# Ten products of a tile of ones at TensorE's start; the first loads and the masks of graphs 4 to 15 rearranged; layer 3 of the last two graphs taken one by one

## What was changed

TensorE's program begins with ten `spin`s between which the mask of group 0 and the rows (biases) are spread. The weight `w0` and `vecs` go to SyncE's queue, `w0` first; `XT` and `ADJ` of group 0 become two transfers; the masks of groups 1 to 3 are broadcast by DMA as integers and turned into floats on GpSimd. In layer 3 the pair (14, 16) becomes (14, 15) and (15, 16). GpSimd's `root_norm` becomes `root` and `shift_mean`. The program orders of all engines change.

```diff
+THIRD = [(0, 4), (4, 8), (8, 12), (12, 14), (14, 15), (15, 16)]
-FIRST_ON_POOL = ODD_A
+FIRST_ON_POOL = SUM_A
...
+        def by_vector(i, a):
+            return a < Q if i < 2 else i == 3 and a == GRAPHS - 1
...
         def _(sp):
-            load_part(0, XT, ADJ)
-            load_part(0, X, X)
-            load_part(0, ADJT, ADJT)
+            sp.dma_start(w0[:, :], w0_d).then_inc(s_w0, 16)
+            load_part(XT)
+            load_part(ADJ)
             sp.dma_start(matrices[:, 0:4 * P], ...)
+            load_part(X)
             sp.dma_start(staging[:, 0:U_IH_CONV * P], conv_d).then_inc(s_conv_w, 16)
+            load_part(ADJT)
+            sp.dma_start(vecs[:, :], vecs_d).then_inc(s_vecs, 16)
...
             load(1)
+            load_mask(1)      # mask_d[:, g * W:(g + 1) * W].broadcast_to((P, W)), 256 KB
             sp.dma_start(staging[:, U_IH_CONV * P:U_SUM * P], gates_d)
             load(2)
+            load_mask(2)
-            sp.wait_ge(s_mask_bits, 1)
             load(3)
+            load_mask(3)
...
         def _(pe):
+            def spin():
+                pe.wait_ge(s_warm, 1)
+                pe.matmul(ps_n[:, 0:P], y[:, 0:P], y[:, P:2 * P], start=True, stop=True)
...
-            interp(0, 2); interp(2, 4); scores(0, 2); spread_mask(0); scores(2, 4); spread_mask(1); turn_prob(0, 2)
-            spread_mask(2); attend(0, 2); turn_prob(2, 4); spread_rows(); attend(2, 4); spread_mask(3); aggregate(0, 2)
-            aggregate(2, 4); weigh1(0, 2); weigh1(2, 4); interp(4, 8); scores(4, 8); centred_weights(); turn_x2(0)
-            interp(8, 12); conv1(0); scores(8, 12); message(0); turn_prob(4, 8); taps(0, 0, 4); attend(4, 8); turn_v(0)
+            spin(); spin(); spin(); spin(); spin(); spin(); spin(); spread_mask(); spin(); spread_rows(); spin()
+            interp(0, 2); spin(); interp(2, 4); scores(0, 2); scores(2, 4); turn_prob(0, 2); attend(0, 2)
+            turn_prob(2, 4); attend(2, 4); aggregate(0, 2); aggregate(2, 4); weigh1(0, 2); weigh1(2, 4); interp(4, 8)
+            scores(4, 8); centred_weights(); turn_prob(4, 8); turn_x2(0); attend(4, 8); interp(8, 12); conv1(0)
...
-            gates_x(14, 16); gates_nmp(14, 16); gates_conv(14, 16); turn_y(12, 14); weigh3(12, 14); turn_y(14, 16)
-            weigh3(14, 16); aggregate3(12, 14); aggregate3(14, 16)
+            gates_conv(14, 16); weigh3(12, 14); turn_y(12, 14); turn_y(14, 15); turn_y(15, 16); weigh3(14, 15)
+            weigh3(15, 16); aggregate3(12, 14); aggregate3(14, 15); aggregate3(15, 16)
...
         def _(act):
-                act.dma_start(w0[:, :], w0_d).then_inc(s_w0, 16)
-                act.dma_start(mask_row, mask_d).then_inc(s_mask_in, 16)
+                act.dma_start(mask_row, mask_d[:, 0:W]).then_inc(s_mask_in, 16)
                 act.dma_start(rows_in[:, :], rows_d).then_inc(s_rows_in, 16)
-                act.dma_start(vecs[:, :], vecs_d).then_inc(s_vecs, 16)
...
-            fetch(); take_inter(0, 2); take_mask(0); take_inter(2, 4); exps(0, 2); take_probT(0, 2); exps(2, 4)
-            take_probT(2, 4); take_mask(1); take_mask(2); take_rows(); high_parts(CONV1); high_parts(EVEN_A)
+            fetch(); take_mask(); take_inter(0, 2); take_inter(2, 4); exps(0, 2); take_probT(0, 2); exps(2, 4)
+            take_probT(2, 4); high_parts(CONV1); high_parts(EVEN_A); take_rows(); take_agg(0, 2); take_agg(2, 4)
...
         def _(dve):
+            def warm():
+                dve.memset(y[:, 0:2 * P], 1.0).then_inc(s_warm, 1)
...
-                dve.wait_ge(s_mask, mid(b))                      # in logits
+                if a < Q:
+                    dve.wait_ge(s_mask, 1)
+                else:
+                    dve.wait_ge(s_mask_far, mid(b) - 1)
...
-            masked_keys(); logits(0, 2); logits(2, 4); residual0(0, 2); residual0(2, 4); moments(0, 0, 2)
-            moments(0, 2, 4); norm0(0, 2); norm0(2, 4); residual1(0, 2); residual1(2, 4); moments(1, 0, 2)
-            centre_matrix(); moments(1, 2, 4); norm1(0, 2); norm1(2, 4); low_parts(CONV1); low_parts(EVEN_A)
-            low_parts(EVEN_B); low_x2T(0); logits(4, 8); low_h1(0); take_emb(0); sum_h1(0); bias_msg(0); logits(8, 12)
+            warm(); masked_keys(); logits(0, 2); logits(2, 4); residual0(0, 2); residual0(2, 4); moments(0, 0, 2)
+            centre_matrix(); moments(0, 2, 4); norm0(0, 2); norm0(2, 4); low_parts(CONV1); residual1(0, 2)
+            residual1(2, 4); moments(1, 0, 2); moments(1, 2, 4); logits(4, 8); norm1(0, 2); norm1(2, 4)
+            low_parts(EVEN_A); low_parts(EVEN_B); low_parts(ODD_A); low_parts(ODD_B); low_x2T(0); residual0(4, 8)
...
+            residual3(12, 14); relu3(14, 15); relu3(15, 16); moments3(12, 14); residual3(14, 15); residual3(15, 16)
+            moments3(14, 15); moments3(15, 16); moments(3, 12, 14); moments(3, 14, 15); moments(3, 15, 16)
+            norm3(15, 16)
...
         def _(pool):
+            def expand_mask(g):
+                pool.wait_ge(s_masks_in[g], 16)
+                pool.tensor_scalar(mask_add[:, g * W:(g + 1) * W], mask_ints(g), 0, MASKED, ALU.is_equal, ALU.mult).then_inc(s_mask_far, 1)
...
-            clear(); affine_forms(); root_norm(0, 0, 2); root_norm(0, 2, 4); bias_x1(0, 2); bias_x1(2, 4)
-            tap_sums(SUM_A); tap_sums(SUM_B); root_norm(1, 0, 2); root_norm(1, 2, 4); distance_rows(0); low_parts(ODD_A)
+            clear(); root(0, 0, 2); root(0, 2, 4); bias_x1(0, 2); bias_x1(2, 4); affine_forms(); root(1, 0, 2)
+            root(1, 2, 4); expand_mask(1); tap_sums(SUM_A); expand_mask(2); tap_sums(SUM_B); low_parts(SUM_A)
...
-            root_norm(2, 12, 14); scale_bias3(12, 14); root_norm(2, 14, 16); scale_bias3(14, 16); root_norm(3, 12, 14)
-            root_norm(3, 14, 16)
+            shift_mean(2, 12, 14); root(2, 14, 15); root(2, 15, 16); scale_bias3(14, 15); scale_bias3(15, 16)
+            shift_mean(2, 14, 15); shift_mean(2, 15, 16); root(3, 12, 14); shift_mean(3, 12, 14); root(3, 14, 15)
+            shift_mean(3, 14, 15); root(3, 15, 16)
```

More of the change, by code:

```diff
@@ L68, in mid, with third @@
     return max(0, -(-q // Q))
+def third(q):
+    return sum(a < q for a, _ in THIRD)
 def back(q):
@@ L220, in four_gnn_layers @@
         s_in = [sem(f"s_in{g}") for g in range(GROUPS)]
-        s_first_scores, s_first_x, s_first_adjt = sem("s_first_scores"), sem("s_first_x"), sem("s_first_adjt")
-        s_first = {XT: s_first_scores, ADJ: s_first_scores, X: s_first_x, ADJT: s_first_adjt}
+        s_first = {kind: sem(f"s_first_{name}") for kind, name in ((X, "x"), (XT, "xt"), (ADJ, "adj"), (ADJT, "adjt"))}
         s_mask_in, s_rows_in, s_w_se = sem("s_mask_in"), sem("s_rows_in"), sem("s_w_se")
+        s_masks_in = [sem(f"s_masks_in{g}") for g in range(GROUPS)]
+        s_mask_far, s_warm = sem("s_mask_far"), sem("s_warm")
         s_one_row, s_mask_bits, s_maskps, s_rowsps = sem("s_one_row"), sem("s_mask_bits"), sem("s_maskps"), sem("s_rowsps")
@@ L277, in pieces_to, with shifts_to @@
         def pieces_to(i, q):
-            return front(q) if i < 2 else back(q)
+            return front(q) if i < 2 else third(q)
+        def by_vector(i, a):
+            return a < Q if i < 2 else i == 3 and a == GRAPHS - 1
+        def shifts_to(i, q):
+            pieces = FRONT if i < 2 else THIRD
+            return sum(a < q and not by_vector(i, a) for a, _ in pieces)
         def slot(i, q):
@@ L387, in split_product, with spread_mask @@
                 return pe.matmul(ps, wl, hi, start=False, stop=stop)
[L389 to L394, removed]
+            def spin():
+                pe.wait_ge(s_warm, 1)
+                pe.matmul(ps_n[:, 0:P], y[:, 0:P], y[:, P:2 * P], start=True, stop=True)
+            def spread_mask():
+                pe.wait_ge(s_one_row, 1)
+                pe.wait_ge(s_mask_bits, 1)
+                pe.matmul(ps_2[:, :], one_row[:, :], mask_bits, start=True, stop=True).then_inc(s_maskps, 1)
             def spread_rows():
@@ L400, in spread_rows @@
                 pe.wait_ge(s_mask, 1)
-                pe.matmul(mask_bank(0)[:, 0:3 * P + SE], one_row[:, :].bitcast(F32), rows_in[:, :], start=True, stop=True).then_inc(s_rowsps, 1)
+                pe.matmul(ps_2[:, 0:3 * P + SE], one_row[:, :].bitcast(F32), rows_in[:, :], start=True, stop=True).then_inc(s_rowsps, 1)
             def interp(a, b):
@@ L597, in turn_y @@
                 pe.wait_ge(s_y, back(b))
-                if a == LAST[0]:
-                    pe.wait_ge(s_gr, back(b))
+                if a >= LAST[0]:
+                    pe.wait_ge(s_gr, back(b) if a == LAST[0] else back(LAST[0]))
                 else:
-                    free(pe, s_relu3, back(earlier(turn_bank, BACK, a)))
+                    free(pe, s_relu3, third(earlier(turn_bank, THIRD, a)))
                 for q in range(a, b):
@@ L608, in weigh3 @@
                 pe.wait_ge(s_y, back(b))
-                if a == LAST[0]:
-                    pe.wait_ge(s_gz, back(b))
+                if a >= LAST[0]:
```

(70 more changed lines are left out.)

124 lines of the change are left out of this document (54 added, 70 removed).

## What the kernel has to compute

```python
def attention(x, mask, adj, W):               # layer 0
    s = einsum('bsd,btd->bst', x @ W, x) * adj
    return softmax(where(mask[:, None, :], s, -1e30)) @ x

def graph_conv(x, adj, weight, bias):         # layer 1
    return adj @ (x @ weight) + bias

def conv_and_messages(x, adj):                # layer 2: a GRU cell
    h = relu(bn1(conv1d_1(x)))
    x_conv = relu(bn2(conv1d_17(h)) + x)      # 17 taps, 128 x 128 each
    s = x @ w_se.T + b_se                     # 3 features
    A = exp(-squared_distance(s, s)) * adj
    x_nmp = A @ relu(x @ w_msg.T + b_msg)
    r, z, n = gates(concat(x_conv, x_nmp) @ w_ih.T, x @ w_hh.T)
    return (1 - z) * n + z * x

def degree_conv(x, adj, W, b):                # layer 3
    d = adj.sum(-1) ** -0.5
    return relu((adj * d[:, :, None] * d[:, None, :]) @ (x @ W.T + b))

x = layernorm(x + attention(...)); x = layernorm(x + graph_conv(...))
x = layernorm(x + conv_and_messages(...)); x = layernorm(x + degree_conv(...))
```

## Where the time went without the edit

| | |
|---|---|
| time, median of 3 | 152.59 us (152.45 to 152.66) |
| profiled execution | 152.34 us, span 150.5 us on the slowest core (147.8 to 150.5 over the cores) |
| busy | TensorE 124.6 us (83%), VectorE 90.8, ScalarE 81.4, GpSimd 79.2 |
| chain that ended last | TensorE 69%, issue 10%, GpSimd 7%, DMA 5%, VectorE 4%, ScalarE 2% |

### Profiler output for the unedited kernel

The page is one execution under the profiler, slowest core; times in us unless marked ns, Lnnn a source line. Parts: engine busy times, 40 slices in busy tenths (PEclk is TensorE's granted clock), DMA queues, the critical chain, the costliest instruction groups (busy, mean ns, idle before and its releaser), DMA issues.

```text
span 150.5 us, 2704 instructions; the slowest of 8 cores (147.8 to 150.5 us)
## 1 busy us (share of the span) xinstructions
PE 124.6 (83%) x805; PEld 108.4 (72%) x805; DVE 90.8 (60%) x330; ACT 81.4 (54%) x189; POOL 79.2 (53%) x161
## 2 busy tenths in 40 slices
PE   0097949779999999999999999999999999982510
PEld 0064528436998998899997889998889999971400
DVE  0124353898798934578787059737449686597561
ACT  3015661249795498854367980633968075851702
POOL 7005029712899870695067648266082876235422
PEclk9999999999999999999999999999999999999555
DMA  2999993000000000000000000000000100100102
GB/s 55 197 302 307 326 360 131 2 0 0 7 2 0 4 0 0 0 0 7 0 0 0 0 0 4 0 2 0 0 7 8 64 0 4 68 2 0 72 0 70
DMA packets 2466, 7.52 MB, mean 50 GB/s; under 512 B 530, under 2 KB 915, under 8 KB 1939
## 3 DMA queue, kind: packets, MB, share of 16 engines
q1 hardware_dynamic: 2160, 7.28, 15.3%
q10 hardware_dynamic: 292, 0.08, 0.3%
HBM read 6.31 MB, written 1.05 MB: 49 GB/s over the span
## 4 chain that ended last, share of the span: by engine, by line
PE 69%; issue 10%; POOL 7%; DMA 5%; DVE 4%; ACT 2%; DVEq 0%; POOLq 0%; ACTq 0%
PE ps_n L385 6%; PE ps_n L387 6%; PE ps_n L386 6%; DMA w<-in_w 5%; PE ps_r L385 4%; PE ps_r L386 4%; PE ps_r L387 4%; POOL rstd L1171 4%; PE ps L445 3%; PE ps L452 2%; PE ps L513 2%; PE ps L434 2%; PE ps L616 2%; PE ps_h L385 1%; PE ps_z L387 1%
## 5 line engine op out<-in xcount | busy, mean ns | idle before, releaser
L1171 POOL TENSOR_TENSOR rstd<-var,half 128x4 f32<-128x4 f32 (+1 forms) x20 | 17.9, 895 | 23.7 <-DVE var L867 15.7
L792 ACT ACTIVATE x<-res,shift,rstd 128x128 f32<-128x128 f32 x38 | 15.8, 491 | 10.3 <-POOL shift L1177 10.3
L385 PE MATMUL ps_n<-h_hi,w_hi 128*128 128x256 f32 x72 | 21.1, 293 | 0.3 <-issue 0.3
L387 PE MATMUL ps_n<-h_hi,w_lo 128*128 128x256 f32 x72 | 20.5, 285 | 0.0
L386 PE MATMUL ps_n<-h_lo,w_hi 128*128 128x256 f32 x72 | 20.5, 285 | 0.0
L385 PEld LDWEIGHTS ps_n<-h_hi,w_hi 128*128 128x128 f32 x72 | 13.6, 189 | 1.0 <-issue 1.0
L386 PEld LDWEIGHTS ps_n<-h_lo,w_hi 128*128 128x128 f32 x72 | 13.6, 189 | 0.1
L387 PEld LDWEIGHTS ps_n<-h_hi,w_lo 128*128 128x128 f32 x72 | 13.6, 189 | 0.0
L852 DVE BATCH_NORM_STATS2 stats<-res 128x6 f32<-128x128 f32 x48 | 10.7, 281 | 0.4
L1199 POOL TENSOR_TENSOR h_lo<-h,h_hi 128x512 fp32r<-128x512 f32 x3 | 4.2, 1397 | 11.9 <-ACT h_hi L726 11.9
L385 PE MATMUL ps_r<-h_hi,w_hi 128*128 128x264 f32 x32 | 9.7, 302 | 0.0
(11 more groups left out here) (267 smaller groups left out, 400.4 us busy)
## 6 DMA issues: line engine op xcount, KB each, us to landing
inputs<-in_inputs SPq DMA_DIRECT2D x3, 1024.0 KB, 17.4
staging<-in_conv SPq DMA_DIRECT2D x1, 1152.0 KB, 12.5
out<-x SPq DMA_DIRECT2D x3, 256.0 KB, 2.0
staging<-in_gates SPq DMA_DIRECT2D x1, 576.0 KB, 14.9
inputs<-in_inputs SPq DMA_DIRECT2D x1, 512.0 KB, 6.7
inputs<-in_inputs SPq DMA_DIRECT2D x2, 256.0 KB, 8.6
matrices<-in_matrices SPq DMA_DIRECT2D x1, 256.0 KB, 8.9
out<-x SPq DMA_DIRECT2D x2, 128.0 KB, 1.8
```

Of the source, the lines that this page charges most:

```text
L385: pe.matmul(ps, wh, hi, start=start, stop=False)
L387: return pe.matmul(ps, wl, hi, start=False, stop=stop)
L792: act.activation((col2 if i == 0 else col)(out, q), (col2 if i < 2 else col)(src, q), ACT.Identity, bias=shift[i][:, j:j + 1], scale=rstd[ ...
L1171: pool.tensor_tensor(rstd[i][:, c], var[i][:, c], half[:, 0:b - a], ALU.pow).then_inc(s_rstd[i], 1)
```

## A guess before measuring

TensorE was taken as full from about 37 to 138 us, leaving only opening and end to move. Opening -3.5 us, end +0.7, middle neutral: 152.6 to 149.8, shaded to 149.5 us, range 146.8 to 152.2.

## Measured

The kernel now needs 1.2% more time.

| | before | changed |
|---|---|---|
| time, median | 152.52 us (152.28 to 152.66, 4 runs) | 154.12 us (153.99 to 154.81, 4 runs) |
| ratio | | 1.0121, 95% interval 1.0090 to 1.0152 |
| span, slowest core | 150.5 us | 152.4 us (profiled execution 154.81 us) |
| TensorE busy, slowest core | 124.6 us | 127.5 us |

What follows compares the result with a forecast made beforehand.

Steps and rivals of the forecast that it cites:

- What bounds the kernel: Whole kernel: TensorE busy in nearly every slice from about 37 us to 138 us; gain in the opening, loss at the end.
- The start, 1.0 us earlier: Opening: with w0 first, XT alone and a small mask transfer, TensorE starts near 6.6 us instead of 7.6, 1.0 us less.
- The serial chain, 2.5 us less: Opening: the copy of mask 0, the three far masks and the rows leave the chain before layer 1, 2.5 us less.
- 1.5 us by the clock: Opening: early products run at half the later rate; if the extra products end that phase sooner, another 1.5 us less.
- The far mask, 1.5 us back: Opening: far mask comes through GpSimd; first group's layer-1 norm waits behind logits of graphs 4 to 7, 1.5 us lost.
- The end, 0.7 us more: Last ten microseconds: last pair's norm gains a root, about 1.0 us more; one-graph last apply gives 0.3 us back.
- The strongest way to the other side: Group 0's layer 2 starts no earlier, middle packs a little worse, end's 0.7 us stays: 153.5 us; slower at 0.10.

## Afterwards

### Why the prediction was wrong

The main cause: the changed order puts the attention of graphs 4 to 7, and the expansion of their mask on GpSimd that it now waits for, ahead of everything that leads group 0 to its first taps. TensorE does nothing for 3.8 to 5.0 us while GpSimd expands the mask (1.95 us) and VectorE and ScalarE work through the logits, the first masked reduction of which took 1.36 us beside a GpSimd addition, instead of 0.29 us; behind them stand group 0's norm and four weight splits on VectorE (3.69 us). With the wait for the expanded mask alone taken away the kernel took 152.78 us instead of 154.12; with the order of the kernel before put back on three engines, and the mask's wait kept, 152.77 us. How much of the first gain is the wait and how much the slow reduction, no run separates. The second cause is the ten products: without them it took 153.17 us. With the wait and the products both gone, and eight products filling what was left of the idle time, it took 151.60 us, faster than the kernel before (ratio 0.9961, interval 0.9945 to 0.9977). Those two causes are shown to be worth 2.4 us together (1.4 and 0.9 us singly), more than the 1.6 us by which the change lost.

- **What bounds the kernel.** The forecast said that TensorE is full from 37 us on and that only the opening and the end can move. Right of its idle time: from the first tap to the last gate product TensorE was idle 0.5 us before and 0.4 us after.
- **The start, 1.0 us earlier.** It came 0.8 us later (7.68 us in the mean instead of 6.88). That the weight would land early was right (1.8 us after its issue instead of 6.9). Two things failed. `XT`, asked for without `ADJ`, landed no sooner: at 6.3 to 7.4 us over the cores, against 6.0 to 7.4 us before. And the mask and the rows now stand ahead of the first `interp` in TensorE's queue, and the first seven products ahead of them hold the mask back by 0.8 us. With the ten products left out the mean start was 7.03 us, so even then nothing was won.
- **The serial chain, 2.5 us less, and 1.5 us by the clock.** From the first `interp` to the first product of layer 1 it was 3.0 us less, against 4.0 us for both terms. That the masks and the rows leave the chain was seen rightly; what they give alone, apart from the other calls that changed place, no run separates. The 1.5 us for the clock came to nothing: without the ten products the same stretch was 11.84 us, with them 11.89 us. On the core where the first pair of `interp` products took 0.60 us instead of 1.22, the granted clock was 0.73 and 0.63 in the next two stretches of 8 us, and on the slowest cores the second pair of `interp` products took 1.06 us, as before. Later, on the slowest core, the granted clock fell to 0.50 as TensorE stood idle from 28 to 32 us, and was at 1.00 again from 38 us on, after TensorE had been busy from 32.4 us. The Trainium skill's page "TensorE: Matmul & The Clock Gate", Part 1, has half rate as the default and activity as what releases it; this trace agrees.
- **The far mask, 1.5 us back.** This is the step that failed, and it is enough to turn the sign: with 1.5 us in its place the program would have ended 1.1 us earlier than before, where it ended 1.9 us later. The way was named, the norm of group 0 behind the logits and the mask, but it was priced as one delay. From layer 1 to the first tap the stretch grew by 6.2 us, of which 1.65 us came back later: 4.55 us net, three times the term. The pass over the mask took 1.95 us, the first reduction behind it 1.36 us, four splits stood where three had been, and TensorE's own queue had the transposes and the attention of graphs 4 to 7 ahead of conv1, so it could not work through the wait.
- **The end, 0.7 us more.** It was 0.4 us less to the end of the last apply, and with the last two graphs taken as a pair again the kernel took 153.96 us, no measurable difference. So the split costs nothing, and the 0.4 us come from other changes at the end, which no run separates. A root of one column took 0.54 us instead of 0.69.
- **The strongest way to the other side** named the very mechanism, group 0's x2 delayed by mask, logits and splits, with 153.5 us, at a chance of 0.10. The measured 154.12 us is that case in its mechanism; its other two terms did not come, as the end cost nothing and the middle took 1.65 us less, and the late start took their place.

The half clock after the hole looked like a loss of its own: TensorE was busy 15.3 us instead of 12.7 in the stretch. But 1.6 us of that is work done early, and with the hole filled by twenty products the granted clock stayed at 1.00 from 28 us on and the kernel took 154.05 us, the same; VectorE's queue ended at the same place 37.5 us into the program. Here a clock that was lost beside an equally late path cost nothing. What stays open is why the kernel without far masks altogether took 153.24 us, more than the one that has them and does not wait, though the slowest core's span was the same in both (150.7 to 151.0 and 150.6 to 151.2 us).

### What to carry to other kernels

Before work is moved ahead in a fixed program order, price the queue behind it on every engine up to the next piece of dense work, and ask what TensorE can do while the moved work makes its round through the others: here the taps that used to cover that round stood behind it. Products meant to raise the clock belong where nothing waits behind them; these delayed a mask by 0.8 us and the clock had fallen again when it mattered. When two paths meet at one product, shortening one shows nothing. And an order put back by half shows nothing either: with conv1 of group 0 put ahead of the attention of graphs 4 to 7, and the taps left behind it, the kernel took 154.5 us; with the first taps put ahead too, 152.8. Work that is moved on one engine also changes what it meets on another: the tap sums on GpSimd met VectorE's reductions, and one reduction took 1.36 us instead of 0.29.

### What the runs showed of the hardware

Turning a 128 x 512 mask from integers into floats with one two-operation pass took 1.95 us on GpSimd with VectorE idle, and 2.09 and 2.26 us in the two later passes with VectorE busy, where an addition of two tiles of that size took 1.26 us. Of a core's 16 masked reductions of 128 x 128 on VectorE twelve took 0.28 to 0.29 us, and one 1.36 us, when GpSimd had started an addition 0.05 us before it (at 30.36 us, until 31.62). With the masks neither loaded nor expanded the additions came earlier, and another reduction took 1.35 us (from 29.61 us to 30.96, beside additions until 30.81). The same four weight splits took 3.69 us beside GpSimd's work and 2.62 us in that run, in which GpSimd was idle meanwhile. The Trainium skill's page "SBUF — State Buffer", section "SBUF: two separate sides", has VectorE, with two inputs in SBUF, and GpSimd contend for a port pair that the first taker keeps for a whole instruction; the two reductions, each of which ended 0.15 us after the addition, agree with that.

The granted clock is written as 1.00 for the opening of most cores of the kernel before, though products there took twice as long as the same products later; it is the durations that tell the rate until the first change is recorded.
